# Attention scores with even heads in rows 0 to 63 and odd heads in rows 64 to 127 of the stacks

## The edit

A stack now holds two heads, an even one in rows 0 to 63 and an odd one in rows 64 to 127; each has its 48 rows of part pairs, then filling, then the three rows of the maximum. Scores are products over 61 (pass A) or 64 rows (pass B), issued as even head, odd head, into two different PSUM banks. A unit of pass A is therefore a pair on two of the three banks, and PE waits for both banks at its start. Stacks are loaded by 24 DMAs per group in place of 12, the maxima by two in place of one. The filling of the stacks is done once by SP DMAs during the first stage (before: POOL memsets in the second), and the constant part of the values `va`, now one tile for both attentions, by nine ACT copies in the first stage (before: POOL memsets at the start of each attention).

```diff
-ROW_MAX = P - 3
+HALF = P // 2
+ROW_MAX = HALF - 3
...
+            sp.wait_ge(g.fill_set, 2)
+            for stack, k, end in ((g.qs, 0, ROW_MAX), (g.ks, 1, HALF)):
+                for r in range(RING):
+                    for odd in range(2):
+                        rows = slice(HALF * odd + NPROD * HD, HALF * odd + end)
+                        src = g.fill[rows, k:k + 1, :].to_broadcast([end - NPROD * HD, GH // 2, S])
+                        sp.dma_start(stack[rows, r, :, :], src).then_inc(g.stacks_filled, 16)
+            sp.wait_ge(g.stacks_filled, 16 * 4 * RING)
...
+            def fill_va(k):
+
+                if k < 8:
+                    part = g.va[:, 2 * k:2 * k + 2, :, HD + 1:VW]
+                    act.copy(part, g.blank[:, 0:1].unsqueeze(2).unsqueeze(3).to_broadcast(list(part.shape))).then_inc(g.va_set, 1)
...
-            return [("win", gi, i, h) for i in range(TB) for h in (0, 2)] + [("turn", gi)]
-        return [("max", gi, h, q, c) for h in range(GH) for q in range(TB) for c in range(q // 4 + 1)] + [("turn", gi)]
+            return [("win", gi, i) for i in range(TB)] + [("turn", gi)]
+        return [("max", gi, pair, q, c) for pair in range(GH // 2) for q in range(TB) for c in range(q // 4 + 1)] + [("turn", gi)]
...
-                        src = scratch[b, w, part, GH * HD * gr:GH * HD * gr + GH * HD, :].rearrange("(h d) s -> d h s", d=HD)
-                        sp.dma_start(dst[HD * c:HD * c + HD, r, :, :], src).then_inc(stacked[r], 16)
+                        src = scratch[b, w, part, GH * HD * gr:GH * HD * gr + GH * HD, :].rearrange("(h o d) s -> o d h s", o=2, d=HD)
+                        for odd in range(2):
+                            at = HALF * odd + HD * c
+                            sp.dma_start(dst[at:at + HD, r, :, :], src[odd]).then_inc(stacked[r], 16)
...
-                if u >= len(A_BANKS):
+                if kind in ("max", "win"):
+                    banks = (bank, A_BANKS[(u + 1) % len(A_BANKS)])
+                    if u + 1 >= len(A_BANKS):
+                        pe.wait_ge(a_used, u + 2 - len(A_BANKS))
...
-                        mm(ps[:, bank, n - P:n], g.ident16[:, :], g.mask_qk[:, :], True, True)
-                    last = mm(ps[:, bank, 0:n], qs[0:ROW_MAX, r, h, P * q:P * q + P], ks[0:ROW_MAX, r, h, BANK * c:BANK * c + n],
-                              not diag, True, skip_group_check=True)
+                        for odd in range(2):
+                            mm(ps[:, banks[odd], n - P:n], g.ident16[:, :], g.mask_qk[:, :], True, True)
+                    for odd in range(2):
+                        rows = rows_of(odd, ROW_MAX)
+                        mm(ps[:, banks[odd], 0:n], qs[rows, r, pair, P * q:P * q + P], ks[rows, r, pair, BANK * c:BANK * c + n],
+                           not diag, True, skip_group_check=True).then_inc(a_full, 1)
...
-                    for j in range(2):
-                        h = 2 * pair + j
-                        diag = kb >= 4 * c
-                        if diag:
-                            mm(ps[:, bank + j, off:off + P], g.ident16[:, :], g.mask_kq[:, :], True, True)
-                        last = mm(ps[:, bank + j, off:BANK], ks[0:P, r, h, P * kb:P * kb + P], qs[0:P, r, h, q0:BANK * c + BANK],
+                    diag = kb >= 4 * c
+                    if diag:
+                        for odd in range(2):
+                            mm(ps[:, bank + odd, off:off + P], g.ident16[:, :], g.mask_kq[:, :], True, True)
+                    for odd in range(2):
+                        rows = rows_of(odd, HALF)
+                        last = mm(ps[:, bank + odd, off:BANK], ks[rows, r, pair, P * kb:P * kb + P], qs[rows, r, pair, q0:BANK * c + BANK],
                                   not diag, True, skip_group_check=True)
```

More of the change, by code:

```diff
@@ L35 @@
 MASKED = -1e30
-BF16_ONES = float(np.array([0x3F803F80], np.uint32).view(np.float32)[0])
 Q_PARTS = (0, 0, 1, 1, 0, 2)
@@ L95, in setup @@
         base_set, ident_ready, masks_set = sem("base_set"), sem("ident_ready"), sem("masks_set")
-        cast = sem("cast")
+        cast, blank_set = sem("cast"), sem("blank_set")
+        g.fill_set, g.stacks_filled, g.va_set = sem("fill_set"), sem("stacks_filled"), sem("va_set")
         x_loaded = [sem(f"x_loaded{c}") for c in range(NC)]
@@ L110, in _ @@
         def _(pool):
+            pool.memset(g.blank[:, 0:1], 0.0).then_inc(blank_set, 1)
+            pool.memset(g.blank[:, 1:2], 1.0).then_inc(blank_set, 1)
             pool.memset(g.ident[:, :], 0.0).then_inc(base_set, 1)
@@ L117, in _ @@
                 pool.memset(m[:, :], 0.0).then_inc(base_set, 1)
-            for m in (g.win_qk, g.win_kq, g.win_prev):
-                pool.memset(m[:, :, :], 0.0).then_inc(base_set, 1)
-            pool.wait_ge(base_set, 10)
+            pool.memset(g.win_qk[:, :, :], 0.0).then_inc(base_set, 1)
+            pool.memset(g.win_kq[:, :], 0.0).then_inc(base_set, 1)
+            pool.wait_ge(base_set, 9)
             pool.affine_select(out=g.ident[:, :], in_=g.ident[:, :], compare_op=ALU.not_equal, fill=1.0, base=0,
                                pattern=[[-1, P]], channel_multiplier=1).then_inc(ident_ready, 1)
+            win_cur = g.win_kq[:, 0:2 * P].rearrange("p (h q) -> p h q", h=2)
+            win_prev = g.win_kq[:, 2 * P:2 * P + 2 * WINDOW].rearrange("p (h q) -> p h q", h=2)
             sel = [(g.head_mask[:, :], ALU.is_ge, 0.0, 0, [[-HD, H]], 1),
@@ L137, in _ @@
                    (g.win_qk[:, :, :], ALU.is_ge, MASKED, 0, [[0, 2], [1, P + WINDOW]], -1),
-                   (g.win_kq[:, :, :], ALU.is_ge, MASKED, 0, [[0, 4], [1, P]], -1),
-                   (g.win_kq[:, :, :], ALU.is_ge, MASKED, WINDOW, [[0, 4], [-1, P]], 1),
-                   (g.win_prev[:, :, :], ALU.is_ge, MASKED, WINDOW - P, [[0, 4], [-1, WINDOW]], 1)]
+                   (win_cur, ALU.is_ge, MASKED, 0, [[0, 2], [1, P]], -1),
+                   (win_cur, ALU.is_ge, MASKED, WINDOW, [[0, 2], [-1, P]], 1),
+                   (win_prev, ALU.is_ge, MASKED, WINDOW - P, [[0, 2], [-1, WINDOW]], 1)]
             for k, (t, op, fill, base, pattern, cm) in enumerate(sel):
@@ L144, in _ @@
                                    channel_multiplier=cm).then_inc(masks_set, 1)
+            for k in range(2):
+                pool.memset(g.fill[:, k, :], float(k)).then_inc(g.fill_set, 1)
+            pool.wait_ge(blank_set, 2)
         @block.vector
@@ L411, in _ @@
         def _(act):
+            def fill_va(k):
+                if k < 8:
+                    part = g.va[:, 2 * k:2 * k + 2, :, HD + 1:VW]
+                    act.copy(part, g.blank[:, 0:1].unsqueeze(2).unsqueeze(3).to_broadcast(list(part.shape))).then_inc(g.va_set, 1)
+                elif k == 8:
+                    part = g.va[:, :, :, HD:HD + 1]
+                    act.copy(part, g.blank[:, 1:2].unsqueeze(2).unsqueeze(3).to_broadcast(list(part.shape))).then_inc(g.va_set, 1)
             norm.scalar(act, g, 0)
@@ L441, in _ @@
                     act.copy(at[:, n % 2, :], ps[:, 4 + n % 2, 0:P]).then_inc(at_ready, 1)
+                if i >= 4:
+                    fill_va(i - 4)
             act.wait_ge(g.wqkv_loaded, 16)
@@ L503, in _, with expert_ffn @@
             tile_stats.finish(dve)
-def expert_ffn(nc, g, inp, name, fill_stacks=False):
+def expert_ffn(nc, g, inp, name):
     with ExitStack() as ctx:
@@ L662, in _ @@
         def _(pool):
[L663 to L672, removed]
             for e in range(NE):
@@ L692, in causal_attention @@
         rest = t("rest", [P, 2, BANK])
-        va = t("va", [P, NT, H, VW])
-        qs, ks = g.qs, g.ks
+        va, qs, ks = g.va, g.qs, g.ks
         pt_own = t("pt", [P, PTS - 4, 2 * BANK])
@@ L707, in causal_attention @@
         stored = [s(f"stored{b}") for b in range(B)]
-        v_ready, va_set = s("v_ready"), s("va_set")
+        v_ready = s("v_ready")
         stacked = [s(f"stacked{r}") for r in range(RING)]
@@ L741, in a_cost @@
             if u[0] == "max":
-                return FIXED + min(BANK, P * (u[3] + 1) - BANK * u[4])
-            return FIXED + 2 * (P + WINDOW)
+                return FIXED + 2 * min(BANK, P * (u[3] + 1) - BANK * u[4])
+            return FIXED + 4 * (P + WINDOW)
         def b_cost(st):
@@ L823, in causal_attention @@
         jobs = [(w, b, half) for b in range(B) for half in range(2) for w in range(2)]
+        rows_of = lambda odd, k: slice(HALF * odd, HALF * odd + k)
+        n_stack = 16 * 4 * NPROD
         block = ctx.enter_context(nc.Block())
@@ L868, in _ @@
                 if gi:
-                    pool.wait_ge(max_stacked, 16 * gi)
+                    pool.wait_ge(max_stacked, 32 * gi)
                 pool.dma_start(scratch_max[gi].rearrange("r p q -> p r q"), np3[:, gi % 2, :, :]).then_inc(max_stored, 16)
                 pool.wait_ge(max_stored, 16 * gi + 16)
```

(94 more changed lines are left out.)

18 lines of the change are left out of this document (8 added, 10 removed).

## The computation

```python
x = x + _L0_attn_a_ref(_layernorm(x), ...)
x = x + _L0_ffn_ref(_layernorm(x), ...)
x = x + _L0_attn_b_ref(_layernorm(x), ...)   # "ab": heads 0-3 causal, heads 4-15 causal with i - j <= 32
x = x + _L0_ffn_ref(_layernorm(x), ...)
x = x + _L1_attn_a_ref(_layernorm(x), ...)
x = x + _L1_ffn_ref(_layernorm(x), ...)
x = x + _L1_attn_b_ref(_layernorm(x), ...)   # "cb": all 16 heads causal
x = x + _L1_ffn_ref(_layernorm(x), ...)

def attend(q, k, v, mask):                   # both attentions
    scores = jnp.einsum('bqhd,bkhd->bhqk', q, k) * 8 ** -0.5
    w = jax.nn.softmax(jnp.where(mask, scores, -jnp.inf), axis=-1)
    return jnp.einsum('bhqk,bkhd->bqhd', w, v)
```

## Baseline

| what | value |
|---|---|
| median of three runs | 1307.16 us (1306.44 to 1308.38) |
| profiled execution: its own time | 1307.37 us |
| profiled execution: its span | 1305.7 us |
| mean granted PE clock | 0.932 of full speed |
| PE busy | 1103.3 us (85%) |
| DVE busy | 839.6 us (64%) |
| ACT busy | 572.2 us (44%) |
| POOL busy | 119.7 us (9%) |
| pass A products, both attentions (ps<-ks,qs) | x672, 175.5 us busy, 311 ns mean |
| pass B products, both attentions (ps<-qs,ks) | x809 seen, 143.7 us busy, 270 ns mean |
| row maxima of cb (DVE) | x384, 191.8 us busy, 551 ns mean |
| row maxima of ab (DVE), causal and windowed | x96, 548 ns mean, and x96, 481 ns mean |

### One profiled run, no edit

The page is one execution under the profiler, slowest core; times in us unless marked ns, Lnnn a source line. Parts: engine busy times, 40 slices in busy tenths (PEclk is TensorE's granted clock), DMA queues, the critical chain, the costliest instruction groups (busy, mean ns, idle before and its releaser), DMA issues. The chain is left out here.

```text
span 1305.7 us, 23057 instructions
## 1 busy us (share of the span) xinstructions
PE 1103.3 (85%) x8286; PEld 791.9 (61%) x8339; DVE 839.6 (64%) x2778; ACT 572.2 (44%) x853; POOL 119.7 (9%) x125
## 2 busy tenths in 40 slices
PE   3893946888897775999999567999999979999997
PEld 1571834546555654899999432444444338999996
DVE  7889385846826455666655679777887445555653
ACT  2342441362363342455543131666556745545541
POOL 4336130000000100000000200000000000000000
PEclk9996977998998985999999788999999998999999
DMA  2004023221104110000000050111001000000001
GB/s 76 1 2 133 1 71 102 41 39 32 25 3 133 29 37 0 1 2 1 1 1 1 1 159 13 23 27 31 18 16 23 3 1 1 1 2 1 1 2 33
DMA packets 34684, 35.41 MB, mean 27 GB/s; under 512 B 3425, under 2 KB 25822, under 8 KB 34526
## 3 DMA queue, kind: packets, MB, share of 16 engines
q1 hardware_dynamic: 33550, 33.14, 10.1%
q0 software_dynamic: 1024, 0.79, 0.3%
HBM read 26.18 MB, written 7.73 MB: 26 GB/s over the span
## 5 line engine op out<-in xcount | busy, mean ns | idle before, releaser
L1526 DVE SCALAR_TENSOR_TENSOR r_z<-ps,r_comb,r_z 128x128 f32<-128x128 f32 x512 | 159.5, 342 | 170.1 <-issue 137.0
L1301 PEld LDWEIGHTS ps<-e_w,r_ht 128*128 128x128 f32 x2048 | 247.7, 192 | 10.9
L1301 PE MATMUL ps<-e_w,r_ht 128*128 128x128 f32 x2048 | 248.5, 275 | 0.0
L1079 DVE TENSOR_REDUCE cb_mx<-ps 128x1 f32<-128x512 f32 (+3 forms) x384 | 191.8, 551 | 39.8 <-PE ps L878 37.8
L1301 PE MATMUL ps<-r_xs,e_w 128*128 128x512 f32 x768 | 213.1, 414 | 0.0
L1384 ACT ACTIVATE r_ht<-ps 128x1024 f32<-128x1024 f32 x128 | 129.7, 1023 | 178.5 <-PE ps L1301 176.6
L878 PE MATMUL ps<-ks,qs 125*128 125x512 bf16 (+4 forms) x672 | 175.5, 311 | 3.1 <-DVE ab_mx L1079 1.2
L1301 PEld LDWEIGHTS ps<-r_xs,e_w 128*128 128x128 f32 x768 | 138.0, 193 | 23.6
L878 PE MATMUL ps<-qs,ks 128*128 128x128 bf16 (+4 forms) x809 | 143.7, 270 | 7.6 <-DMA qs<-scratch_max 4.5
L878 PEld LDWEIGHTS ps<-ks,qs 125*128 125x128 bf16 x672 | 66.5, 101 | 41.7 <-DVE cb_mx L1079 13.6
L1043 ACT ACTIVATE cb_pt<-ps 128x1024 f32<-128x1024 f32 (+2 forms) x64 | 51.8, 810 | 90.2 <-PE ps L878 89.6
(11 more groups left out here) (327 smaller groups left out, 1651.9 us busy)
## 6 DMA issues: line engine op xcount, KB each, us to landing
f_w<-in_L_ffn_w SPq DMA_DIRECT2D x16, 512.0 KB, 6.7
qs<-scratch SPq DMA_DIRECT2D x96, 64.0 KB
ks<-scratch SPq DMA_DIRECT2D x96, 64.0 KB
scratch<-ab_mixed SPq DMA_DIRECT2D x8, 384.0 KB, 3.1
scratch<-cb_mixed SPq DMA_DIRECT2D x8, 384.0 KB, 3.1
x<-n_L_attn_a_hidden_states SPq DMA_DIRECT2D x4, 256.0 KB, 3.8
la_raw<-in_L_ffn_w SPq DMA_DIRECT2D x1, 1024.0 KB, 8.6
out<-x SPq DMA_DIRECT2D x4, 256.0 KB, 2.9
```

What stands on the lines that cost most here:

```text
L1079: dve.tensor_reduce(mx[:, gi % 2, c, h, q:q + 1], ps[:, bank, 0:n], AX.X, ALU.max).then_inc(a_used, 1)
L1301: mm = lambda o, l, r, a=True, z=True: pe.matmul(o, l, r, start=a, stop=z)
L1526: dve.scalar_tensor_tensor(z[:, ti, :], ps[:, 4 + k % 2, P * i:P * i + P], comb[:, n % 2, i, e // EG, e % EG:e % EG + 1], z[:, ti, :], ALU ...
```

## On the chip

Slower: a run takes 3.1% more time than it did.

The changed kernel takes 1347.0 us (median of 4, 1346.22 to 1352.32) against 1307.77 us: ratio 1.0306, 95% interval 1.0275 to 1.0338. It is 39 us slower; 1285 us was predicted, with a range up to 1312.

A forecast was written before the change was run, and what follows sets the result against it. PE was taken as the busiest engine but not alone: mid-cb 94.8 of 100 us against DVE's 81.0, in the tail 60.8 against ACT's 45.4. Terms -10 - 12 - 8 + 8 = -22 us gave 1285 us, range 1258 to 1312.

The forecast's parts named there:

- row halves overlap: Score products: if row halves run side by side as the mixing's column tiles do, each pair costs one product.
- 62 us of cb's products: PE in cb: of about 125 us of score products up to 62 us go; in ab about 28.
- let the masks stay: Both attentions: masks, 0.055 us each, and mixing stay as they are.
- a pair on two of three banks starves DVE: Pass A in cb: about 20 us of new DVE idle time against some 40 us idle now.
- a net of -10 us: Pass A in cb: gains about 10 us despite DVE's new idle time.
- the reaction, from signal to the next full tile: Pass A: 0.6 us, covered by a 512-column tile (0.685 us), not by a 128-column one (0.282 us).
- The tail of cb: Last 65 us of cb, pass A run out: falls towards ACT's 45 us, about 12 us gained.
- In ab 8 us were to be gained: Attention ab: 8 us gained, its DVE having more room.
- The doubled stack DMAs: Start of each attention: twelve more DMAs at 0.34 us delay the first group by 4 us, 8 in all.
- The fills: Filling of the stacks and constant values, moved elsewhere: weighs about nothing.
- The strongest way to the other side: Halves don't overlap, or PE blocked on two banks starves DVE (20 us) plus DMAs (8): roughly 1325 us; slower 0.16.

## Looking back

### Why the prediction failed

The measured outcome, 1307.8 to 1347.0 us, has two main causes of about equal size, and the experiments separate them. First, waiting for two of three PSUM banks at once. Pairs with this wait, put alone into the kernel before, took it from 1304.9 to 1346.2 us, +41 us. Taken out of the changed kernel whose masks were already added in row halves, the wait gave 35 us back (1302.9 to 1267.5 us). Second, going between full-array masks and half-row products: with the masks added by 64-row products, the changed kernel fell from 1347.0 to 1302.9 us, 44 us. Against them stand 20 us from the moved fills (1304.9 to 1284.6 us, alone), and 17 us that the row halves bring once both prices are gone (1284.6 to 1267.5 us, net of all else that the change adds). From 1304.9 us, -20 - 17 + 35 + 44 = +42 us. Taking the joint wait away alone does not help: with one bank awaited and the masks left over the full array, each masked pair goes between full-array and half-row products more often, and the kernel took 1407.2 us.

Point by point, with ab and cb the two attentions, and the head (pass A almost alone), middle (both passes) and tail (pass B alone) of each:

- That row halves overlap was argued from column tiles that do, and was right: two half-row products of 256 columns last 0.28 us together and start 3 ns apart. That 62 us of cb's products would go was wrong as a price for PE: a masked pair of 256 columns rose from 0.33 to 0.43 us, because the mask stayed a full-array product between half-row products. The prediction let the masks stay, at 0.055 us each. They stayed in number; the distance from mask to product went from 58 to 152 ns. This step failed first: the new mode was costed by its products and not by its borders. The trace of the kernel before had such a border: its mixing in column tiles started 0.31 us after a 512-column product, not 0.22 us.
- That a pair on two of three banks starves DVE was seen, with 20 us of new idle time in cb set against a gain of PE, for a net of -10 us. The new idle time was 36.5 us (39.8 to 76.3 us before the maxima of cb), and cb's head and middle became 41.8 us longer. The term was too small because the reaction, from signal to the next full tile, was taken as 0.6 us at the full clock. With pairs over full rows DVE signalled the first tile of 256 columns, reduced the second in 0.38 us and stood still for 0.48 us more: a reaction of 0.86 us, at a clock of 0.60 in the head of cb (0.91 before, 0.57 in the changed kernel). With PE kept busy there by extra products the clock came back to 0.97 and 9 of the 16.6 us that pairs cost the head with it. The prediction had no clock in it at all.
- The tail of cb was to fall by about 12 us towards ACT's busy time, read from the last 65 us as if pass A had run out there. It had not: the last maxima ended at 1027.6 us of 1065, so the tail was 37.3 us long, with ACT busy for 28.1 us. It went to 38.9 us, and with masks in row halves and one bank awaited it is 35.6 us. What holds it above ACT's time (the turns between a score, its exponential and the mixing are the candidate) was not tried.
- In ab 8 us were to be gained. Its middle went from 140.4 to 160.5 us, with the clock from 0.98 to 0.77; it is 142.3 us once the masks are in row halves. There the changes between modes are the larger part: pairs alone over full rows had 143.0 us.
- The doubled stack DMAs were to cost 8 us and cost none that shows: from the first issue to the first row maximum of ab 11.5 us passed before and 11.7 us after, in cb 11.1 and 10.6 us, though SP needed 8.9 us for 24 issues in place of 4.1 us for 12. In ab PE waited for a stack to land both times and began 10.8 us after the first issue before, 10.7 us after, so the longer issuing was hidden.
- The fills were taken to weigh about nothing: moving them brought 20 us. The POOL memsets did not lie on a chain of waits, but five of the six large ones each held for about 5 us a DVE instruction that did, and the other held one for 3.2 us.
- The strongest way to the other side (PE, blocked on two banks, hands its gain to DVE's starvation and the DMAs) named the right mechanism for half of the loss. It was put at 1325 us, though its terms, 20 and 8 us over 1307, add to 1335 us. The border between modes was missing from it.

SP's issues after, for the point on the DMAs:

```profile
170.50 4.74 SPq L862 DMA_DIRECT2D qs<-scratch  x12
175.28 4.10 SPq L862 DMA_DIRECT2D ks<-scratch  x12
```

### What to carry to other kernels

Packing small products into parts of the array pays only if all that runs between them uses the same partition of the array: count the borders, 0.1 us each here, against what the overlap saves, and bring masks and other helpers into the same mode (here that gave back 44 us). Where a consumer frees buffers one by one, issue in units of one: a producer that needs two of three buffers at once leaves its consumer one tile in hand, and a slower producer, the lower clock included, then shows: with the clock at 0.59 or 0.60 the head of cb took 66.9 us with the joint wait and 55.8 us with one bank awaited, masks in row halves in both. Look at what POOL does while DVE runs short critical instructions, even where POOL is on no chain of waits.

### What the runs showed of the hardware

- A POOL memset of 32x6144 elements and a DVE instruction of 128x16 elements that start together both last 5.2 us; the DVE instruction alone takes 0.17 us. Moving such fills to DMA and ACT was worth 20 us of 1305. The Trainium skill, "GPSIMD Engine Reference", section 1, has POOL's SBUF interfaces shared with VectorE, with contention for DVE instructions in a 2-port mode or with two SBUF inputs. The trace agrees on the contention, but not for the second kind: nine instructions with two inputs took their usual 0.19 us beside a memset.
- A change between full-array and 64-row products costs about 94 ns at the full clock (58 to 152 ns from mask to product) and 141 ns at the half clock (106 to 247 ns).
- In the kernel with the most changes of mode the granted clock fell to a mean of 0.64 over 194 us of ab, although PE's records cover 187.6 us of it; before, it was 0.98 with 123.3 of 140.4 us covered. In these traces the busy share of PE's records does not tell the granted clock.
- Two extra products behind each pair, pure waste, made a kernel 8 us faster; the clock over that stretch was 0.97 in place of 0.60.
